# Routing weights of a mixture of experts held four times, on groups of 32 rows

### What is the reference?

```python
flat = _rmsnorm(x, ln2_w).reshape(-1, Cx)
probs = jax.nn.softmax(flat @ router_w.T, axis=-1)
tp, ti = jax.lax.top_k(probs, TOPK)                      # TOPK = 2, NE = 8, C = 64
tp = tp / (jnp.sum(tp, axis=-1, keepdims=True) + 1e-09)
weights = jnp.sum(tp[..., None] * jax.nn.one_hot(ti, NE, dtype=flat.dtype), axis=1)
for e in range(NE):
    hh = jax.nn.silu(flat @ w1[e].T) * (flat @ w3[e].T)
    out = out + weights[:, e:e + 1] * (hh @ w2[e].T)
```

### What was edited?

The parts of the weights are kept in four copies, each in 32 columns (16 used, 16 zero) of a 128-column tile; the transposes give 128 rows, and the copy to SBUF takes all of them. Route k reads copy k and its own selector, both on rows 32k to 32k+31. GpSimd clears the tile once beforehand.

```diff
@@ -91,8 +91,8 @@
         exact_in_t = sb("exact_in_t", [128, width_of(EXACT_COLS)], bf16)
         eye_b = exact_in_t[:, columns(EXACT_COLS)["eye"]]
         exact = {name: exact_t[:, at] for name, at in columns(EXACT_COLS).items()}
-        sel_t = sb("sel_t", [2 * NE, NE // 2, 128], f32r)
-        sel_in_t = sb("sel_in_t", [2 * NE, NE // 2, 128], bf16)
+        sel_t = sb("sel_t", [128, 128], f32r)
+        sel_in_t = sb("sel_in_t", [128, 128], bf16)
         w1_t, w3_t = (sb(n, [128, BLOCKS // 2, 128]) for n in ("w1_t", "w3_t"))
         w2_t = sb("w2_t", [128, BLOCKS, C])
 
@@ -160,8 +160,8 @@
         ON_POOL = (4, 6, 10, 3)
         ON_DVE = (0, 1, 5, 7, 11, 2, 8, 9)
         UPS = (0, 1, 4, 5, 6, 7, 10, 11, 2, 3, 8, 9)
-        weight_parts = sb("weight_parts", [128, TILES, 2, NE], f32r)
-        weights_t = sb("weights_t", [2 * NE, USED], f32r)
+        weight_parts = sb("weight_parts", [128, TILES, NE // 2, 32], f32r)
+        weights_t = sb("weights_t", [128, USED], f32r)
         route_sb = sb("route_sb", [128, USED])
         ups = sb("ups", [128, len(ON_POOL), USED])
         silu = sb("silu", [128, BLOCKS, USED])
@@ -315,7 +315,7 @@
             sp.dma_start(norm_t[:], norm_c).then_inc(norm_in, 16)
             sp.dma_start(decay_t[:], decay_c).then_inc(decay_in, 16)
             sp.dma_start(exact_in_t[:].bitcast(f32), exact_c).then_inc(exact_in, 16)
-            sp.dma_start(sel_in_t[:].rearrange("p k c -> p (k c)").bitcast(f32), sel_c).then_inc(sel_in, 16)
+            sp.dma_start(sel_in_t[:].bitcast(f32), sel_c).then_inc(sel_in, 16)
             sp.dma_start(attn_t[:], attn_c).then_inc(attn_in, 16)
             sp.dma_start(mask_t[:].bitcast(f32), mask_c).then_inc(mask_in, 16)
             sp.dma_start(out_t[:], out_c).then_inc(out_in, 16)
@@ -339,6 +339,7 @@
             nc.gpsimd.tensor_scalar(w_mean[:], w_sum[:], 1 / C, None, ALU.mult).then_inc(mean_w_made, 1)
             pool.wait_ge(exact_in, 16)
             nc.gpsimd.tensor_copy(exact_t[:], exact_in_t[:]).then_inc(exact_ready, 1)
+            nc.gpsimd.memset(weight_parts[:].bitcast(f32), 0.0).then_inc(parts_zeroed, 1)
             pool.wait_ge(sel_in, 16)
             nc.gpsimd.tensor_copy(sel_t[:], sel_in_t[:]).then_inc(sel_ready, 1)
 
@@ -532,7 +533,7 @@
                 if b == 8:
 
                     act.wait_ge(weights_t_done, 1)
-                    nc.scalar.activation(weights_t[:], bank(LOGIT_BANK)[0:2 * NE, 0:USED], ACT.Copy).then_inc(weights_t_ready, 1)
+                    nc.scalar.activation(weights_t[:], bank(LOGIT_BANK)[:, 0:USED], ACT.Copy).then_inc(weights_t_ready, 1)
             act.wait_ge(route_done, NE // 2)
             nc.scalar.activation(route_sb[:], bank(item_bank(("route", NE // 2 - 1)))[:, 0:USED], ACT.Copy).then_inc(route_ready, 1)
             for n, b in enumerate(ON_POOL):
@@ -777,9 +778,13 @@
             shares = share[:].unsqueeze(2).broadcast_to([128, TILES, NE])
             chain[0] += 2
             nc.vector.tensor_tensor(weight[:], exps[:, 1], shares, ALU.mult).then_inc(top_step, 1)
-            nc.vector.tensor_tensor(weight_parts[:, :, 0], exps[:, 1], shares, ALU.mult).then_inc(top_step, 1)
+            v.wait_ge(parts_zeroed, 1)
+            four = [128, TILES, NE // 2, NE]
+            nc.vector.tensor_tensor(weight_parts[:, :, :, 0:NE], exps[:, 1].unsqueeze(2).broadcast_to(four),
+                                    share[:].unsqueeze(2).unsqueeze(2).broadcast_to(four), ALU.mult).then_inc(top_step, 1)
             v.wait_ge(top_step, chain[0])
-            nc.vector.tensor_tensor(weight_parts[:, :, 1], weight[:], weight_parts[:, :, 0].bitcast(f32), ALU.subtract)\
+            nc.vector.tensor_tensor(weight_parts[:, :, :, NE:2 * NE], weight[:].unsqueeze(2).broadcast_to(four),
+                                    weight_parts[:, :, :, 0:NE].bitcast(f32), ALU.subtract)\
               .then_inc(weights_ready, 1)
 
             v.wait_ge(flat_ready, TILES)
@@ -1202,7 +1207,8 @@
 
                 item = ("route", k)
                 wait_taken(item)
-                last = nc.tensor.matmul(bank(item_bank(item))[:, 0:USED], sel_t[:, k, :], weights_t[:], start=True, stop=True)
+                rows = slice(32 * k, 32 * k + 32)
+                last = nc.tensor.matmul(bank(item_bank(item))[:, 0:USED], sel_t[rows], weights_t[rows], start=True, stop=True)
                 last.then_inc(route_done, 1)
 
             def up(b):
@@ -1235,7 +1241,7 @@
                 gate(b)
             pe.wait_ge(weights_ready, 1)
             for i in range(TILES):
-                last = nc.tensor.matmul(bank(LOGIT_BANK)[0:2 * NE, cols(i)], weight_parts[:, i].rearrange("p n e -> p (n e)"),
+                last = nc.tensor.matmul(bank(LOGIT_BANK)[:, cols(i)], weight_parts[:, i].rearrange("p k c -> p (k c)"),
                                         exact["eye"][:, 0:tokens_in(i)], start=True, stop=True)
             last.then_inc(weights_t_done, 1)
             for b in range(10, BLOCKS):
@@ -1331,7 +1337,9 @@
     of_expert = np.zeros((2, NE, NE // 2, 2, C), f)
     for e in range(NE):
         of_expert[:, e, e // 2, e % 2] = 1
-    shared["sel_c"] = _bf16(of_expert.reshape(2 * NE, -1))
+    table = np.zeros((NE // 2, 32, 2 * C), f)
+    table[:, :2 * NE] = of_expert.transpose(2, 0, 1, 3, 4).reshape(NE // 2, 2 * NE, 2 * C)
+    shared["sel_c"] = _bf16(table.reshape(128, -1))
 
     units = THIRDS * C
     for name, key in (("w1", "L0_ffn_w1"), ("w3", "L0_ffn_w3")):
```

More of the change, by code:

```diff
@@ L214, in audio_tower @@
             sem(n) for n in ("sq3_ready", "ms_done", "ln3_done", "rs3_ready", "flat_ready", "base_ready"))
-        logits_done, logits_ready, tanh_ready, rest_ready, top_step, weights_ready, weights_t_done, weights_t_ready = (
-            sem(n) for n in ("logits_done", "logits_ready", "tanh_ready", "rest_ready", "top_step", "weights_ready", "weights_t_done",
+        logits_done, logits_ready, tanh_ready, rest_ready, top_step, parts_zeroed, weights_ready, weights_t_done, weights_t_ready = (
+            sem(n) for n in ("logits_done", "logits_ready", "tanh_ready", "rest_ready", "top_step", "parts_zeroed", "weights_ready", "weights_t_done",
                              "weights_t_ready"))
```

### What did one profiled run look like?

The page is one execution under the profiler, slowest core; times in us unless marked ns, Lnnn a source line. Parts: engine busy times, 40 slices in busy tenths (PEclk is TensorE's granted clock), DMA queues, the critical chain, the costliest instruction groups (busy, mean ns, idle before and its releaser), DMA issues.

```text
span 71.4 us, 1504 instructions; the slowest of 8 cores (70.2 to 71.4 us)
## 1 busy us (share of the span) xinstructions
PE 65.1 (91%) x580; PEld 44.5 (62%) x580; DVE 35.8 (50%) x112; ACT 38.2 (53%) x88; POOL 11.1 (16%) x26
## 2 busy tenths in 40 slices
PE   3999999999999999896999999979999988999930
PEld 1337657767788759374476766637759735938910
DVE  4789940235524047856993903130227836767210
ACT  0977911437150597393078578653588999054000
POOL 6600015000000000000222070000000100568500
PEclk9999999999999999999999999999999999999999
DMA  0892969899200000000000000000000000000002
GB/s 1 240 136 50 246 148 248 196 301 312 111 0 0 0 9 0 0 5 0 0 0 0 0 9 0 0 0 0 0 9 0 0 0 0 0 0 0 0 0 53
DMA packets 2152, 3.71 MB, mean 52 GB/s; under 512 B 401, under 2 KB 1314, under 8 KB 2146
## 3 DMA queue, kind: packets, MB, share of 16 engines
q1 hardware_dynamic: 1778, 3.05, 16.6%
q10 hardware_dynamic: 368, 0.57, 3.1%
HBM read 3.53 MB, written 0.09 MB: 51 GB/s over the span
## 4 chain that ended last, share of the span: by engine, by line
PE 76%; DVE 11%; ACT 6%; issue 2%; DVEq 0%
PE psum L814 8%; PE psum L804 8%; PE psum L1230 5%; PE psum L1038 5%; PE psum L1055 4%; PE psum L1216 4%; PE psum L1011 3%; PE psum L827 3%; PE psum L855 2%; PE psum L846 2%; ACT q_t L464 2%; PE psum L1220 2%; PE psum L1041 2%; PE psum L867 2%; PE psum L894 2%
## 5 line engine op out<-in xcount | busy, mean ns | idle before, releaser
L694 DVE TENSOR_REDUCE neg_max<-psum 128x1 f32<-128x768 f32 (+2 forms) x8 | 7.3, 952 | 2.5 <-PE psum L1013 2.4
L507 ACT ACTIVATE probs<-psum 128x768 f32<-128x768 f32 x8 | 6.4, 811 | 2.5 <-PE psum L1041 1.6
L804 PE MATMUL psum<-idle 128*128 128x512 bf16 x13 | 5.7, 613 | 1.2 <-DVE idle L546 1.2
L814 PE MATMUL psum<-x_half,w_conv 128*64 128x192 f32 x64 | 6.3, 334 | 0.0
L1038 PE MATMUL psum<-q_t,k_t 128*128 128x256 f32 (+1 forms) x20 | 5.5, 368 | 0.0
L1011 PE MATMUL psum<-k_t,q_t 128*128 128x512 f32 (+1 forms) x16 | 4.8, 395 | 0.7 <-ACT k_t L466 0.6
L350 POOL CAST max_parts<-neg_max 128x2 bf16<-128x2 f32 (+1 forms) x4 | 0.8, 191 | 27.2 <-DVE neg_max L694 27.2
L814 PEld LDWEIGHTS psum<-x_half,w_conv 128*64 128x64 f32 x64 | 4.1, 136 | 1.1 <-issue 0.2
L748 DVE TENSOR_TENSOR hid<-psum,silu 128x368 f32<-128x368 f32 x8 | 4.0, 536 | 1.6 <-PE psum L1220 0.9
L531 ACT ACTIVATE silu<-psum 128x368 f32<-128x368 f32 x12 | 4.6, 496 | 0.0
L1198 PE MATMUL psum<-flat,w_t 64*128 64x368 f32 x24 | 4.5, 494 | 0.0
(11 more groups left out here) (167 smaller groups left out, 123.5 us busy)
## 6 DMA issues: line engine op xcount, KB each, us to landing
w_t<-in_w SPq DMA_DIRECT2D x3, 384.0 KB, 8.3
attn_t<-in_attn_c SPq DMA_DIRECT2D x1, 545.0 KB, 6.6
conv_t<-in_conv_c ACTq DMA_DIRECT2D x2, 256.0 KB, 4.1
x_half<-in_x_a SPq DMA_DIRECT2D x1, 200.0 KB, 4.8
x_half<-in_x_b SPq DMA_DIRECT2D x1, 200.0 KB, 2.5
out_t<-in_out_c SPq DMA_DIRECT2D x1, 200.0 KB, 7.0
norm_t<-in_norm_c SPq DMA_DIRECT2D x1, 196.0 KB, 2.6
decay_t<-in_decay_c SPq DMA_DIRECT2D x1, 192.0 KB, 4.3
```

The source lines that it names most:

```text
L507: nc.scalar.activation(probs[:, some, g], bank(first, first + 2).rearrange("p a t -> p (a t)")[:, 0:768], ACT.Exp).then_inc(probs_ready, 1)
L694: nc.vector.tensor_reduce(neg_max[:, i, heads[0]:heads[-1] + 1], src.rearrange("p (h t) -> p h t", t=w), AX.X, ALU.max, negate=True).then_ ...
L804: nc.tensor.matmul(bank(n), idle[:, 0:128], idle[:], start=True, stop=True)
L814: last = nc.tensor.matmul(bank(n)[SIDES[s], 0:HALF], w_conv[:, j, :], x_half[n][:, s, j:j + HALF], start=(j == 0), stop=(j == PAIRS - 1))
```

### How long did it take before?

| | us |
|---|---|
| median of 3 runs | 73.17 (72.99 to 73.18) |
| the profiled execution, its own time | 73.2 |
| its span on the slowest core | 71.4 (all cores 70.2 to 71.4) |
| PE busy | 65.1 (91%) |
| PE weight loads busy | 44.5 (62%) |
| VectorE (DVE) busy | 35.8 (50%) |
| ScalarE (ACT) busy | 38.2 (53%) |
| GpSimd (POOL) busy | 11.1 (16%) |

### Did it help?

The kernel now needs 2.2% more time.

The kernel became slower: 74.78 us median of 4 runs (74.54 to 74.95), against 73.18 us (72.99 to 73.30) for the kernel before in the same comparison; the ratio is 1.0215, 95% interval 1.0195 to 1.0236. The profiled execution took 74.54 us, its slowest core 72.7 us.

What follows compares the result with a forecast made beforehand. The prediction took a serial chain across VectorE and TensorE to bound the kernel where the change acts. Adding 0.15 + 0.17 - 0, about 0.3 us, to 73.17 us, it forecast 73.48 us, range 73.15 to 73.75.

Steps and rivals of the forecast that it cites:

- That the stretch is one serial chain, and that the wide products and transposes lie on it: From routing weights to first up product: nearly every piece waits in turn; wide products add 0.15 us, transposes 0.1 to 0.25.
- That the overlap of the four routes brings nothing: Route products before the ups, 0.94 us together: only the first is on the path, so overlap gains 0, at best 0.1.
- The sum of about 0.3 us: Whole path: 0.15 us for wide products plus 0.17 for wide transposes minus 0 for overlap, from 73.17 to 73.5 us.
- that everything behind the longer chain only moves with it: Behind the transposes: gates, weights copy and first route move along with the added 0.1 to 0.25 us.
- The strongest way to a faster kernel: Routes and gates: routes overlap, first route (0.38 us) shortens, longer transposes partly hidden under gates; 72.9 us, chance of faster 0.1.

### Why was the prediction wrong?

The main cause of the outcome is TensorE's clock. The change makes the chain ahead of the up products 0.35 us longer, and on some cores the granted clock then falls from 2.4 to 1.2 GHz just as the ups start; they take 4.52 instead of 2.83 us, 1.70 us more. With two idle products put in before the ups, and nothing else changed, the clock stayed full on every core in the nine executions counted and the kernel took 73.53 us, against 74.78 us without them and 73.2 us before the change.

Below, the stretch is the time from VectorE's first maximum of the logits to the last copy of the output on one core, and a fallen core is one whose mean clock over the execution was 0.976 or 0.977.

- **That the stretch is one serial chain, and that the wide products and transposes lie on it: right.** The products cost 0.15 us (forecast 0.15) and the transposes 0.20 us, from 0.34 to 0.54 (forecast 0.1 to 0.25). The kernel with wide products alone had a stretch of 14.06 us at full clock, with wide transposes alone 14.11 us, with both 14.26 us, and before 13.91 us.
- **That the overlap of the four routes brings nothing: right.** They took 0.61 us instead of 0.94, but the first up waits for VectorE's first multiply. With the row groups alone, on the narrow parts, the kernel took 73.05 us, ratio 0.9984 (0.9962 to 1.0006), and the stretch stayed 13.91 us. The Trainium skill ("TensorE: Matmul & The Clock Gate", Part 3: Packing small matmuls — row/col tiling) says that products on separate row groups run concurrently. The trace agrees that they overlap: four products of 430 ns each lie within 0.61 us.
- **The sum of about 0.3 us: right at full clock.** The kernel with its clock held by idle products was 0.31 us above the one before.
- **The step that failed: that everything behind the longer chain only moves with it.** The forecast has no term for TensorE's clock, and so took the ups at their old 2.83 us. The clock was full everywhere before, but without much room to spare. With the wide products alone (stretch 0.15 us longer) it fell on 28% of the core executions, with the wide transposes alone (0.20 us) on 33%, with neither but VectorE's first multiply held back (0.34 us) on 23%, with both parts wide and the routes one after another (0.35 us) on 41%, and with the whole change on 31%; in the kernel before it fell on none of 208. So the forecast way, slower, came out, but most of the loss isn't the one that was forecast: about 0.3 of 1.6 us are the longer chain, and 1.25 us the clock.
- **The strongest way to a faster kernel, 72.9 us by a shorter first route and delay hidden under the gates: it didn't come about.** From the start of the first route to the start of VectorE's first multiply it is 0.47 us before (59.16 to 59.63) and 0.47 us after (58.79 to 59.26), and the gate products between the transposes and the routes stayed at 0.82 us in the chain.

Why does a fall on 10 of 32 core executions cost the whole kernel? The time is that of the slowest of eight cores. If each fell independently in about a third of the cases, all eight would keep their clock in (2/3) to the power 8, an estimate of 4% of executions; in fact each execution had at least one fallen core. Why is it 1.6 us and not 0.35 + 1.70 = 2.05? The fallen core isn't the one that was latest anyway. In the profiled execution the fallen core reached the stretch at 53.85 us, the slowest core of before at 54.57; 2.05 - 0.72 = 1.33 us, and the spans are 72.7 and 71.4 us.

Which cores fall isn't pure chance. In the profiled executions of the five kernels with a longer stretch and no idle products, all 12 fallen cores reached the stretch between 53.65 and 54.10 us of their span; of the other 28 cores, 8 reached it earlier, 14 later and 6 within that time. So the latest cores never fell, which is why the kernel loses less than 2.05 us. The moment isn't enough by itself: in the kernel before, with the idle products and with the overlap alone, 14 cores reached the stretch within the same time and none fell. The bounds of that time are read after the fact from these traces.

What the clock responds to is narrowed down, not settled. It isn't the visible idle time alone: a gap of 0.50 us before the ups, left by overlapping routes, brought no fall in 80 core executions, while wide transposes with the old gaps (0.19 and 0.30 us) brought 16 in 48. It fits all eight kernels that nearly the same TensorE work, spread over a longer stretch, lets it fall, and that added work (the two idle products) prevents it. That was put together after the fact from these runs. How far it depends on the columns streamed, on the rows used or on the values wasn't taken apart, and the run with overlap alone had constant values in three of its four routes.

The Trainium skill ("TensorE: Matmul & The Clock Gate", Part 1: The HAM clock gate) says that half rate is the default, and that recent activity of the array is what releases the full rate. That a stretch with its work spread thinner can lose the full rate is in line with this; that 0.15 us more is enough is what the runs here show. The trace agrees with the two levels: 0.50 in the fallen stretch and 1.00 around it.

### What carries over to other kernels?

Before pricing a change that delays a stretch where TensorE is thinly loaded, ask whether the clock has room to spare there; here 0.15 to 0.35 us of delay ahead of a dense stage cost 1.70 us in that stage, and on eight cores one fallen core is enough. Look at the granted clock of each core, in every execution, before looking for the loss in the instructions. Where the clock falls, a few idle products in the wait, on data and a bank that nobody needs, are a cheap test of how much of the loss is the clock: here two gave back 1.25 of 1.60 us. They don't show what made it fall.

### What did the runs show of the hardware?

- With the same kernel and the same lengths within it, one core falls and another doesn't: core 0 fell and core 1 didn't, with lengths equal to 0.01 us in the chain up to the ups but an arrival 0.30 us apart (53.85 and 54.15 us). On the 12 fallen cores with a trace, the record of the clock has it fall 0.08 to 0.53 us after the first up started and stay low for 3.41 us, and it cost 1.66 to 1.70 us each time (stretches of 15.92 to 15.96 us and, in the kernels with one wide part, 15.76 to 15.81 us).
- Four products of 32 rows on separate row groups took 0.61 us in the changed kernel and 0.72 us in the kernel with the overlap alone, against 0.94 us one after another. The first three start within 0.01 us of one another and end 0.44 us later together. The fourth starts 0.18 us after them (0.29 us in the other kernel), about 0.05 us after ScalarE has ended the silu that reads the same PSUM bank. What keeps the four from taking the time of one is that wait for a bank, and each takes 430 ns instead of about 330 ns.
- Two products of VectorE grew by 0.08 and 0.07 us from 24 to 96 elements (174 to 252 ns, 184 to 257 ns), and the load of a 4-byte operand from 94 to 189 ns from 16 to 128 columns; the routes' own loads of 128 columns took 182 ns.
